# Quantisation scales in one chain, LayerNorm and gate by token block, and GpSimd's place between them in a transformer kernel

**Profiler page.** One profiled execution on the slowest core, in us unless ns is written; L12 is line 12 of the kernel. 1 busy time (PEld: TensorE's weight loads), 2 busy tenths in 40 slices (PEclk: granted clock), 3 DMA queues, 4 the chain that ended last, 5 costly groups with the idle time before them and its releaser, 6 DMA issues.

```text
span 163.8 us, 4211 instructions; the slowest of 8 cores (155.2 to 163.8 us)
## 1 busy us (share of the span) xinstructions
PE 140.1 (86%) x1719; PEld 100.6 (61%) x1719; DVE 66.2 (40%) x225; ACT 71.7 (44%) x264; POOL 82.7 (51%) x70
## 2 busy tenths in 40 slices
PE   6699686893489989889998798199999999999991
PEld 2364355672258678777633697178777868778650
DVE  1818959667526453632499893001010101101013
ACT  3139965552157353172000279302927547274420
POOL 3724806989920009709999963799402950000000
PEclk9999877899779999999579999758999999999998
DMA  5999999999999999999500069971999998000001
GB/s 124 237 287 352 326 340 342 332 348 344 344 342 346 338 348 336 350 352 320 214 4 0 0 180 290 270 292 24 362 302 326 290 382 370 10 4 4 0 0 64
DMA packets 6276, 38.90 MB, mean 237 GB/s; under 512 B 721, under 2 KB 994, under 8 KB 1906
## 3 DMA queue, kind: packets, MB, share of 16 engines
q1 hardware_dynamic: 6258, 38.64, 70.8%
HBM read 38.38 MB, written 0.26 MB: 236 GB/s over the span
## 4 chain that ended last, share of the span: by engine, by line
PE 63%; DVE 18%; ACT 6%; issue 5%; DMA 4%; SPq 0%; POOL 0%; DVEq 0%; ACTq 0%
PE ps L1173 20%; PE ps L1157 14%; DMA ring<-attn_w 4%; PE ps L343 3%; ACT ring L612 3%; DVE xn_xT L290 3%; PE ps L740 3%; DVE region L991 2%; PE ps L1182 2%; PE ps L1135 2%; DVE m L990 2%; PE ps L404 2%; DVE ring L529 2%; PE ps L765 2%; DVE wmx L308 1%
## 5 line engine op out<-in xcount | busy, mean ns | idle before, releaser
L714 POOL TENSOR_TENSOR ring<-ring 128x1024 bf16<-128x1024 f32 x32 | 59.7, 1902 | 14.2 <-DMA ring<-experts 14.2
L1173 PE MATMUL ps<-ring,region 128*64 128x256 f32 x256 | 32.5, 409 | 3.8 <-issue 3.8
L1273 ACT ACTIVATE region<-ps,rest_sb 128x64 f32<-128x64 f32 x128 | 27.1, 369 | 6.5 <-PE ps L1157 6.5
L1173 PEld LDWEIGHTS ps<-ring,region 128*64 128x64 f32 x256 | 20.5, 147 | 14.0 <-issue 5.3
L1245 DVE SCALAR_TENSOR_TENSOR region<-ps,gsl,region 128x256 bf16<-128x256 f32 x8 | 3.9, 484 | 56.2 <-ACT region L1281 53.2
L1157 PEld LDWEIGHTS ps<-region,ring 128*128 128x128 bf16 x768 | 23.2, 98 | 2.6 <-issue 1.9
L1157 PE MATMUL ps<-region,ring 128*128 128x64 bf16 x768 | 24.3, 193 | 0.0
L343 PE MATMUL ps<-identb 128*128 128x128 bf16 x164 | 14.9, 232 | 0.0
L1281 ACT ACTIVATE region<-ps,gsl 128x256 bf16<-128x256 f32 x8 | 3.8, 474 | 24.1 <-PE ps L1173 24.1
L612 ACT ACTIVATE ring<-ring,nmax 128x120 f32<-128x120 f32 x32 | 12.2, 384 | 2.9 <-PE ps L413 1.6
L343 PEld LDWEIGHTS ps<-identb 128*128 128x128 bf16 x164 | 11.4, 105 | 2.2 <-issue 1.4
(11 more groups left out here) (215 smaller groups left out, 206.1 us busy)
## 6 DMA issues: line engine op xcount, KB each, us to landing
ring<-experts SPq DMA_DIRECT2D x32, 1024.0 KB, 21.3
ring<-ffn_w SPq DMA_DIRECT2D x2, 512.0 KB, 8.1
region<-attn_w SPq DMA_DIRECT2D x1, 1024.0 KB, 9.6
ring<-ffn_w SPq DMA_DIRECT2D x1, 1024.0 KB, 12.6
ring<-attn_w SPq DMA_DIRECT2D x2, 376.0 KB, 6.1
rest_sb<-rest SPq DMA_DIRECT2D x1, 294.5 KB, 9.3
xs<-x SPq DMA_DIRECT2D x1, 256.0 KB, 3.0
ring<-attn_w SPq DMA_DIRECT2D x1, 256.0 KB, 6.7
```

The source lines that it names most:

```text
L714: pool.tensor_tensor(w1b[s][:, k, :, 0], w1[s][:, k, :], w1b[s][:, k, :, 1], ALU.subtract).then_inc(w1_ready, 1)
L1173: last = pe.matmul(bank(4 + r % 2)[CAP * i:CAP * i + CAP, 0:D], h[e % 4][:, j, :], w2[e % SLOTS][:, j, :], start=(j == 0), stop=(j == EF - ...
L1273: last = act.activation(h[e % 4][:, j, :], bank(e % 4)[:, j * CAP:j * CAP + CAP], ACT.Gelu_apprx_tanh, bias=b1T[:, e, j:j + 1])
```

**Starting point.**

| What | Value |
|---|---|
| median of 3 runs | 164.92 us |
| the profiled execution | 165.53 us |
| its span, slowest core | 163.8 us (cores: 155.2 to 163.8) |
| TensorE matmuls, busy | 140.1 us (86%) |
| GpSimd busy | 82.7 us (51%) |
| ScalarE busy | 71.7 us (44%) |
| VectorE busy | 66.2 us (40%) |
| chain that ended last | TensorE 63%, VectorE 18%, ScalarE 6%, issue 5%, DMA 4% |
| mean granted clock, slowest core | 0.924 |
| second attention and gate, and the routing after them | about 60 to 91 us |
| experts | about 91 us to the end |

**Reference program.**

```python
x = x + tanh(g_xattn[0]) * cross_attention_16_heads(layernorm(x), ctx_120_tokens, mask) @ Wout.T
# quantised feed-forward: every weight of W_fc and W_proj rounded with one step per tensor
scale = max(abs(w)) / 127
wq = clip(round(w / scale), -128, 127) * scale
h = gelu(ln(x) @ wq_fc.T + b_fc + 2 * (ln(x) @ A_fc.T) @ B_fc.T)
x = x + tanh(g_ffn[0]) * (h @ wq_proj.T + b_proj + 2 * (h @ A_proj.T) @ B_proj.T)
x = x + tanh(g_xattn[1]) * one_head_attention(layernorm(x), ctx)
# 16 experts with 64 places each; tokens of width 256, hidden width 1024
affinity = exp(sinkhorn_6_rounds(layernorm(x) @ gate_query.T / exp(log_temp)))
gates, idx = top_k(affinity, CAP)          # each expert takes its tokens
y = gelu(expert_in @ w1[e] + b1[e]) @ w2[e] + b2[e]
x = x + tanh(g_ffn[1]) * scattered(gates * y)
```

**Modification.** One transpose, one reduction and one product now find both weight maxima, at chunks 4 to 6; the second weight is loaded and reduced earlier. Three of the four widenings of the softmax's reciprocals move from ScalarE to GpSimd, and ScalarE copies chunks 1, 3, 5 and 7 instead of 2 and 5. The LayerNorm after the first attention is done block by block: its first block's statistics, inverse root and normalisation come inside the end of the attention, and GpSimd waits for both normalised blocks before it goes on to the second weight. GpSimd's halves of expert weights are dealt 0, 8, 1, 23 over the four stretches in place of 3, 2, 3, 24. The transposes, copies and score or gate products of the second attention and of the gate go by block, with fewer filling matmuls (4 in place of 9) behind the transposes. The scaling of `b2` moves behind the last copy of gathered tokens. The top-k stays as it is.

```diff
-        COPY_ACT = (2, 5)
+        COPY_ACT = (1, 3, 5, 7)
...
+            ld(wpj, ffn_w[:, KT * FF:], ld_pj)
             ld(attn1, attn1_w, ld_attn1)
-            ld(wpj, ffn_w[:, KT * FF:], ld_pj)
...
-        def dve_first_normed(dve):
-            for n in range(NT):
-                dve.bn_stats(st[:, n, :], xs[:, n, :]).then_inc(ln_stat, 1)
-                dve.wait_ge(ln_stat, 3 * n + 1)
-                dve.bn_aggr(mv[:, n, :], st[:, n, :]).then_inc(ln_stat, 1)
-                dve.wait_ge(ln_stat, 3 * n + 2)
-                dve.tensor_scalar(vpe[:, n:n + 1], mv[:, n, 1:2], EPS, None, ALU.add).then_inc(ln_stat, 1)
-            for n in range(NT):
-                dve.wait_ge(rstd_ready, n + 1)
-                dve.tensor_scalar(xn[:, n, :], xs[:, n, :], mv[:, n, 0:1], rstd[:, n:n + 1],
-                                                 ALU.subtract, ALU.mult).then_inc(xn_ready[0], 1)
-
-        def pool_first_rstd(pool):
-            for n in range(NT):
-                pool.wait_ge(ln_stat, 3 * n + 3)
-                pool.tensor_tensor(rstd[:, n:n + 1], vpe[:, n:n + 1], mhalf[:, n:n + 1], ALU.pow).then_inc(rstd_ready, 1)
+        def dve_block_stats(dve, L, n):
+            before = LN_BLOCKS * L + 3 * n
+            dve.bn_stats(st[:, n, :], xs[:, n, :]).then_inc(ln_stat, 1)
+            dve.wait_ge(ln_stat, before + 1)
+            dve.bn_aggr(mv[:, n, :], st[:, n, :]).then_inc(ln_stat, 1)
+            dve.wait_ge(ln_stat, before + 2)
+            dve.tensor_scalar(vpe[:, n:n + 1], mv[:, n, 1:2], EPS, None, ALU.add).then_inc(ln_stat, 1)
+        def pool_block_rstd(pool, L, n):
+            pool.wait_ge(ln_stat, LN_BLOCKS * L + 3 * n + 3)
+            pool.tensor_tensor(rstd[:, n:n + 1], vpe[:, n:n + 1], mhalf[:, n:n + 1], ALU.pow).then_inc(rstd_ready, 1)
+        def dve_block_normed(dve, L, n):
+            dve.wait_ge(rstd_ready, NT * L + n + 1)
+            dve.tensor_scalar(xn[:, n, :], xs[:, n, :], mv[:, n, 0:1], rstd[:, n:n + 1],
+                                             ALU.subtract, ALU.mult).then_inc(xn_ready[L], 1)
         def pool_rstd(pool, L):
-            pool.wait_ge(ln_stat, LN_FIRST + LN * L)
+            pool.wait_ge(ln_stat, 2 * LN_BLOCKS + LN * (L - 1))
             pool.tensor_tensor(rstd[:, :], vpe[:, :], mhalf[:, :], ALU.pow).then_inc(rstd_ready, 1)
-        def dve_normed(dve, L):
-            dve.wait_ge(rstd_ready, NT + L)
-            for n in range(NT):
-                dve.tensor_scalar(xn[:, n, :], xs[:, n, :], mv[:, n, 0:1], rstd[:, n:n + 1],
-                                                 ALU.subtract, ALU.mult).then_inc(xn_ready[L], 1)
-
-        def pe_transposed(pe, ready, tokens, L, to):
-            for n in range(NT):
-                pe.wait_ge(ready, n + 1)
-                for k in range(KT):
-                    last = pe.transpose(bank(to)[:, k * S + n * P:k * S + n * P + P], tokens[:, n, k * P:k * P + P], ident[:, :])
+        def pe_block_transposed(pe, ready, tokens, L, n, to):
+            pe.wait_ge(ready, n + 1)
+            for k in range(KT):
+                last = pe.transpose(bank(to)[:, k * P:k * P + P], tokens[:, n, k * P:k * P + P], ident[:, :])
             last.then_inc(xT_mm[L], 1)
-        def act_xT(act, L, src):
-            act.wait_ge(xT_mm[L], 1)
-            act.activation(xT.rearrange("p k s -> p (k s)"), bank(src), ACT.Copy).then_inc(xT_ready[L], 1)
+        def act_block_xT(act, L, n, src):
+            act.wait_ge(xT_mm[L], n + 1)
+            act.activation(xT[:, :, n * P:n * P + P], bank(src, S).rearrange("p (k t) -> p k t", k=KT), ACT.Copy).then_inc(xT_ready[L], 1)
...
-        def pe_maxima_as_row(pe, i, row):
-
-            pe.wait_ge(absmax, i + 1)
-            pe.transpose(row, wmx[:, i:i + 1], ident[:, :]).then_inc(absmax_rows, 1)
-
-        def dve_row_maximum(dve, i, row):
-            dve.wait_ge(absmax_rows, i + 1)
-            dve.tensor_reduce(wtop[0:1, i:i + 1], row, AX.X, ALU.max).then_inc(row_max, 1)
-
-        def pe_maximum_spread(pe, i, col):
-            pe.wait_ge(row_max, i + 1)
-            pe.matmul(col, ones[0:1, 0:P], wtop[0:1, i:i + 1], start=True, stop=True).then_inc(max_spread, 1)
-
-        def dve_steps(dve, i, col):
-
-            dve.wait_ge(max_spread, i + 1)
-            dve.tensor_scalar(wsc[:, 0, i:i + 1], col, 1.0 / 127.0, None, ALU.mult).then_inc(step_size, 1)
-            dve.wait_ge(step_size, 3 * i + 1)
-            dve.reciprocal(wsc[:, 1, i:i + 1], wsc[:, 0, i:i + 1]).then_inc(step_size, 1)
-            dve.wait_ge(step_size, 3 * i + 2)
-            dve.tensor_scalar(wsc[:, 2, i:i + 1], wsc[:, 1, i:i + 1], 2.0, None, ALU.mult).then_inc(step_size, 1)
+        def pe_maxima_as_rows(pe, rows):
+            pe.wait_ge(absmax, 2)
+            pe.transpose(rows, wmx[:, 0:2], ident[:, :]).then_inc(absmax_rows, 1)
+        def dve_row_maxima(dve, rows):
+            dve.wait_ge(absmax_rows, 1)
+            dve.tensor_reduce(wtop[0:2, 0:1], rows, AX.X, ALU.max).then_inc(row_max, 1)
+            dve.wait_ge(row_max, 1)
+            dve.tensor_scalar(wtop[0:2, 1:3], ident[0:2, 0:2], wtop[0:2, 0:1], None, ALU.mult).then_inc(row_max, 1)
+        def pe_maxima_spread(pe, cols):
+            pe.wait_ge(row_max, 2)
+            pe.matmul(cols, ones[0:2, 0:P], wtop[0:2, 1:3], start=True, stop=True).then_inc(max_spread, 1)
+        def dve_steps(dve, cols):
+            dve.wait_ge(max_spread, 1)
+            dve.tensor_scalar(wsc[:, 0, :], cols, 1.0 / 127.0, None, ALU.mult).then_inc(step_size, 1)
+            dve.wait_ge(step_size, 1)
+            dve.reciprocal(wsc[:, 1, :], wsc[:, 0, :]).then_inc(step_size, 1)
+            dve.wait_ge(step_size, 2)
+            dve.tensor_scalar(wsc[:, 2, :], wsc[:, 1, :], 2.0, None, ALU.mult).then_inc(step_size, 1)
...
+            def inverse_widened(p):
+                n, m = p // KT, p % KT
+                pool.wait_ge(rsum_ready, p + 1)
+                if p >= 2:
+                    pool.wait_ge(rT_mm, p - 1)
+                pool.tensor_copy(wide[:, p % 2, :].rearrange("p (h a) -> p h a", a=A),
+                                 rsum[:, n, HM * m:HM * m + HM].unsqueeze(2).broadcast_to([P, HM, A])).then_inc(wide_ready, 1)
             pool.wait_ge(ld_rest, 16)
             pool.wait_ge(ld_lora_b, 16 * 2)
             pool.wait_ge(lora_cleared, 3)
             pool.tensor_copy(b_fc[0:R], lora_b[0:R, 0:FF]).then_inc(b_fc_ready, 1)
             pool.tensor_copy(b_fc[STRIP:STRIP + R], lora_b[0:R, 0:FF]).then_inc(b_fc_ready, 1)
+            pool.wait_ge(b_fc_ready, 2)
+            inverse_widened(0)
...
+            inverse_widened(1)
...
+            inverse_widened(2)
             pool.wait_ge(step_size, 2)
             pool.tensor_scalar(wfc, wfc, wsc[:, 1, 0:1], ROUND, ALU.mult, ALU.add).then_inc(fc_scaled, 1)
             pool.wait_ge(fc_scaled, 1)
             pool.tensor_scalar(fc_int, wfc.rearrange("p (k f) -> p k f", k=KT), -ROUND, 1.0, ALU.add, ALU.mult).then_inc(fc_ready, 1)
+            for n in range(NT):
+                pool_block_rstd(pool, 1, n)
+            pool.wait_ge(xn_ready[1], NT)
...
                 if p == 0:
                     pe.wait_ge(v0_ready, 1)
-                if p == 1:
-                    pe.wait_ge(step_size, 1)
...
+                if n == 0:
+                    pe.wait_ge(step_size, 1)
...
                 if c == 2:
                     weighted(0)
                     inverse_spread(0)
-                    pe.wait_ge(ones_set, 1)
-                    pe_maxima_as_row(pe, 0, ROW)
                 if c == 4:
-                    pe_maximum_spread(pe, 0, bank(5)[:, 3 * P - 1:3 * P])
                     weighted(1)
                     inverse_spread(1)
+                    pe_maxima_as_rows(pe, bank(1)[0:2, 0:P])
+                if c == 5:
+                    pe.wait_ge(ones_set, 1)
+                    pe_maxima_spread(pe, bank(1)[:, P:P + 2])
                 if c == 6:
                     pe.wait_ge(ld_attn1, 16)
                     inverse_spread(2)
                     weighted(2)
                     projected(0)
-            pe_maxima_as_row(pe, 1, bank(7)[0:1, 0:P])
             pe.wait_ge(x_attn0, 1)
             inverse_spread(3)
             weighted(3)
-            pe_maximum_spread(pe, 1, bank(7)[:, P:P + 1])
             projected(1)
...
                 if c == 1:
                     dve.wait_ge(ld_fc, 16 * 2)
                     greatest(dve, 0, wfc)
-                if c == 5:
+                if c == 3:
+                    normalised(0)
                     dve.wait_ge(ld_pj, 16)
                     greatest(dve, 1, wpj)
-                if c == 3:
-                    dve_row_maximum(dve, 0, ROW)
-                    normalised(0)
-                if c == 4:
-                    dve_steps(dve, 0, bank(5)[:, 3 * P - 1:3 * P])
+                if c == 5:
+                    dve_row_maxima(dve, bank(1)[0:2, 0:P])
+                if c == 6:
+                    dve_steps(dve, bank(1)[:, P:P + 2])
```

(124 more changed lines are left out.)

**Outcome.** Faster: a run takes 2.8% less time than it did.

The changed kernel took 160.21 us (median of 4 runs, 159.85 to 161.04), the kernel before beside it 165.24 us (4 runs). The ratio is 0.9717, 95% interval 0.9649 to 0.9785: faster by 2.8%. This ratio is that of the means, and the times given are medians.

What follows compares the result with a forecast made beforehand. A serial path through LayerNorm, transposes and the quantised layer was taken to set the start of the TensorE-bound experts. Gains of 4.3 - 1 + 1 + 1 = 5.3 us, perhaps 0.5 us of clock, gave 159.2 us, 80% range 156 to 162.6.

Steps and rivals of the forecast that it cites:

- The direction: Whole kernel: faster; chances 0.87 faster by over 1%, 0.08 within 1%, 0.05 slower by over 1%.
- the main mechanism: Second LayerNorm: GpSimd's scaling and rounding of the second weight holds up VectorE's two normalisations, 4.63 us of the chain.
- the main size: Second LayerNorm: making GpSimd wait leaves about 0.3 us for the remaining block, so 4.3 us go.
- the gain of clock: Whole kernel: perhaps 0.5 us, since TensorE idles less.
- the sum: All terms ahead of the experts: 4.3 - 1 + 1 + 1 = 5.3 us, and perhaps 0.5 us of clock.
- The step: First attention: 1 us lost to VectorE waiting in its end, about 1 us gained as head sums skip the first maximum.
- the later roots: End of the first attention: roots queue behind GpSimd's delayed first weight, block 0's normalisation makes VectorE wait; 1 us taken off.
- the dropped wait for the first maximum: First attention: weighted head sums no longer wait for the first maximum (1.29 us), worth about 1 us.
- Second attention and gate by block: Before the scores: later copies and products leave their first halves under other work, about 0.5 us in each of two stages.
- a bound on the gain: Two stages done by block: the inverse root that stays limits the gain of about 0.5 us each.
- its bad case: Late maxima queue rounding, roots and the attention's last block on GpSimd for 5 us; eight halves delay the third root: 166 us.

Runs made afterwards that it cites:

- the first experiments: Follow-up runs starting with GpSimd's wait for both normalised blocks added alone to the kernel before: 160.68 us, against 163.86 us for the kernel before beside it.
- six and three halves: Changed kernel with 6 halves of expert weights ahead of the third LayerNorm's root and 3 behind, instead of 8 and 1: 158.71 and 160.87 us.

**Why the prediction was right, and where it was not.**

The prediction was 159.2 us with a range of 156 to 162.6, and 160.21 us was measured. The direction, the main mechanism and the main size were right. The attention was put at no change and grew, the second attention and the gate were forecast shorter and grew, and the gain of clock came in one stage and was lost in two. The stretches from the first mask to the gate's differences gave 1.9 us together (55.9 to 54.0), where the sum had 5.8. That the kernel's time came so near the forecast is luck in part: the stretch among the experts, which the forecast left alone, was 1.4 us shorter on the median core, and its scatter decides which core is the slowest.

**The main cause, rightly named.** The forecast was that GpSimd's scaling of the second weight holds up VectorE's two normalisations of the second LayerNorm, and that making GpSimd wait until they are done gives back 4.3 us. The kernel is faster because these normalisations no longer stand behind GpSimd's operations: the stretch from the attention's last addition to the hidden layer's first product fell from 8.0 to 3.7 us. That one wait added alone to the kernel before brought the two normalisations from 4.62 to 0.74 us, this stretch to 4.1 us, and the kernel to 160.68 us, beside 163.86 us without it. The span of the median core, which depends less on the slowest core's stalls, fell from 160.1 to 154.5 us with the wait alone and to 156.6 us with the whole change: by this measure the rest of the change took back about 2 us of what the wait gives. Taken out of the changed kernel, the wait left one normalisation of 2.07 us instead of 0.41, ending 0.15 us after the GpSimd operation that had started just before it. Page "SBUF — State Buffer" of the Trainium skill, section "Who interferes with whom", says that VectorE and GpSimd share a pair of SBUF ports as an exclusive lock, that a `tensor_scalar` whose operands meet certain conditions can take it, and that the one that comes second waits until the first has finished. The trace agrees, with 3.87 us for two normalisations beside two subtractions of GpSimd that took 3.80 us.

The whole 4.3 us was put down to the wait, and that is too much. Without the wait the changed kernel needed 5.3 us for this stretch: normalising the first block inside the attention already saved 2.7 us of it, and the wait the other 1.6. In the kernel's time the wait is not shown there: without it the changed kernel took 160.43 us in one run.

**The attention: the wrong sum.** The step held that the later roots cost 1 us and the dropped wait for the first maximum gives 1 us back, so the first attention would stay as long. It went from 22.0 to 24.2 us. With the two chains of maxima put back into the changed kernel it took 20.1 us: the single chain costs 4.1 us, and the rest of the change saves 1.9. The prediction saw the wait that the single chain removes (1.29 us of TensorE) but not the two that it puts in, 1.32 and 1.88 us of TensorE close together, with the granted clock at 0.73 and 0.70 in the stretches around and after them and a projection of 2.08 us instead of 1.08. VectorE's wait for the first block's root, priced at 1 us, was 1.34 us in the trace; with that block's normalisation moved behind the attention the attention's stretch fell by 1.8 us.

**Second attention and gate by block: the gain came, and the late root took more.** About 0.5 us less in each of the two was forecast. From the feed-forward's last addition to the gate's differences it took 1.6 us more (9.3 before, 4.0 + 6.9 after). The prediction took the third LayerNorm's root only as a bound on the gain, and named the eight halves of expert weights that GpSimd splits ahead of it only in its bad case; the sum has them at nothing. On the slowest core they ran for 14.79 us from 44.95 us on and the root started at 59.74 us, though its variance had been ready since 57.97 us. With six halves there the same step took 2.4 us instead of 4.0. The gain by block itself was about what was forecast: in the changed kernel without the wait, where the root was in time and the clock stayed full, the two stretches took 2.4 and 5.6 us, against 3.1 and 6.2 before.

**The clock: won in one stage, lost in two.** Half a us was forecast, since TensorE would idle less. In the hidden layer it did, and the layer went from 16.6 to 15.2 us. In the kernel before, TensorE waited there for the two normalised blocks, and the granted clock was low behind these waits; first TensorE's timeline (in brackets its idle time before), then windows (the granted clock is the third figure from the end), both of the slowest core before:

```profile
40.08 0.41 PE L792 MATMUL ps<-ident,xn_xT 128*128 128x128 f32 x2 [2.04 <-DVE xn_xT L290]
42.54 0.44 PE L792 MATMUL ps<-ident,xn_xT 128*128 128x128 f32 x2 [2.05 <-DVE xn_xT L290]
```
```profile
41.00:45.00 4.00, 2.00 (x9) 1.00 (x10) 2.25 (x3) 0.66 (x2) 4.00 (x3) 0.79 1.04 346
45.00:50.00 5.00, 4.42 (x29) 2.78 (x26) 1.60 (x5) 3.13 (x8) 1.09 (x1) 0.82 0.98 351
```

In the changed kernel's slowest core it was 1.00 in both windows. With the wait alone the hidden layer took 15.5 us, so most of this gain too comes from the removed stall. But the changed kernel had a lower clock than the kernel before in the attention, as said, and in the second attention and gate: from 55 to 67 us it was 0.86 on seven of eight cores, where all eight had 0.99 or 1.00 before. Over the whole span of the slowest core the mean granted clock was 0.924 before and 0.921 after, so over the whole kernel this term is not there.

**The slowest core.** That stalls among the experts scatter by a few us was said and holds: 53.4 to 59.7 us for the same stretch on the cores before. The kernel before took 165.24 us beside the changed kernel and 163.86 us beside the first experiments, so the 5.0 us between 165.24 and 160.21 may hold a draw of this size, 1.4 us. The median core's span, 160.1 us in those runs of 163.86 us, was 3.5 us more than the changed kernel's. No run here tells how much of the 5.0 us is the draw.

**What to carry to other kernels.**

Look for VectorE instructions whose duration in the trace is many times that of their like elsewhere, and lay GpSimd's timeline beside them: if they end where a GpSimd operation ends, a wait on GpSimd's side can be worth most of the difference where GpSimd has time to spare; here it took 3.9 us out of a stretch of 8.0. Small steps count too: one of 0.17 us was held to 0.94 us. When two short reductions to a scalar are joined into one, count the waits that the joint chain puts into the order of each engine, not only those that it takes out; here saving small operations lengthened the stage by 4.1 us. And when an engine off the critical path is made to yield, price what stands in its queue behind the work that is now late.

**What the runs showed of the hardware.**

While GpSimd had operations queued, VectorE got one blocked instruction through for each of them: beside GpSimd's scaling and rounding of 1.99 and 2.46 us the two normalisations of the kernel before took 2.07 and 2.63 us, on all eight cores within 0.01 us, and beside two subtractions of 1.9 us they took 3.87 together. A small instruction can be held as well: with six and three halves a `tensor_scalar` on 128x2 took 0.94 us beside GpSimd's subtractions on all eight cores, against 0.17 us alone, and in the changed kernel 1.96 or 1.97 us on three cores.

Not every VectorE instruction is held. In the changed kernel a `tensor_scalar` on 128x1, a BatchNorm statistic on 128x256 and a product with one operand in PSUM all ran inside GpSimd's rounding from 32.98 to 35.47 us at the length that they have elsewhere; VectorE's timeline:

```profile
33.69 0.43 DVE L269 BATCH_NORM_STATS2 st<-xs 128x6 f32<-128x256 f32 x1
...
34.37 0.15 DVE L273 TENSOR_SCALAR vpe<-mv 128x1 f32<-128x1 f32 x1
34.45 0.29 DVE L559 TENSOR_TENSOR xn_xT<-ps,xn_xT 128x128 f32<-128x128 f32 x1
```

No run here varies the shape alone, so what parts 128x1 from 128x2 is not shown.
